# Fused adaLN attention and mixture-of-experts block: the place of a tile's statistics and of the division of q

## The edit

In the projection stage the statistics of tile i + 2 are computed by VectorE just ahead of phi of q of tile i; before, those of tile i + 1 stood at the start of tile i's work, behind phi of q of tile i - 1. In dense steps 10 to 13 `normalise_q(i + 2)` stands directly behind the scaling of s and the first block slots of the step, ahead of `add_attention(i + 1)` and `norm_2(i + 1)`; before, it stood at the end of the step. The number of instructions on the engines is the same.

```diff
             def next_norm(i, b):
-                statistics(i, xq[:, i, :])
                 modulate(i, xq[:, i, :], mods[:, CA, b, :], mods[:, SA, b, :])
...
-            def tile(i, b, d=None, row=None, gates=(), wo=None):
+            def tile(i, b, d=None, row=None, gates=(), wo=None, ahead=True):
                 next_norm(i + 1, b)
...
                 rest_of_hT(i + 1)
+                if ahead:
+                    statistics(i + 2, xq[:, i + 2, :])
                 phi_q(i)
...
             rest_of_hT(1)
+            dve.wait_ge(x_in[2], 16)
+            statistics(2, xq[:, 2, :])
             phi_q(0)
-            dve.wait_ge(x_in[2], 16)
             dve.wait_ge(sb_in, 16)
             tile(1, 0, B, SB)
...
             tile(TB - 3, 0, gates=(0,))
-            tile(TB - 2, 0, gates=(1,))
+            tile(TB - 2, 0, gates=(1,), ahead=False)
...
             dve.wait_ge(x_in[3], 16)
-            tile(TB - 1, 1, wo=0)
+            statistics(TB, xq[:, TB, :])
+            tile(TB - 1, 1, wo=0, ahead=False)
...
                 scale_up(i)
                 for s in a:
                     block_slot(s)
+                if i + 2 < NT:
+                    normalise_q(i + 2)
                 if i + 1 < NT:
                     add_attention(i + 1)
                     norm_2(i + 1, [lambda s=s: block_slot(s) for s in b])
...
                 if i == LAST_STEP:
                     gate_y(BLOCKS - 1)
-                if i + 2 < NT:
-                    normalise_q(i + 2)
                 rest_of_s(i)
...
             normalise_q(0)
+            statistics(TB + 1, xq[:, TB + 1, :])
             next_norm(TB + 1, 1)
```

## What the kernel has to compute

```python
mod = (silu(c) @ wmod).reshape(B, 6, 1, -1)
sa, ca, ga, sb, cb, gb = (mod[:, j] for j in range(6))   # ga, gb: magnitude floored at 0.25
h = layernorm(x) * (1 + ca) + sa
q, k, v = elu(h @ Wq.T) + 1, elu(h @ Wk.T) + 1, h @ Wv.T   # 16 heads of 32
kv = einsum('bhtd,bhte->bhde', k, v)
z = 1 / (einsum('bhtd,bhd->bht', q, k.sum(axis=2)) + 1e-6)
x = x + ga * (einsum('bhtd,bhde,bht->bhte', q, kv, z) @ Wo.T)
h = layernorm(x) * (1 + cb) + sb
combine = normalised weights of the top 2 of 8 experts, from softmax(h / norm(h) @ router_w)
x = x + gb * sum_e combine[:, e] * (h @ Wa[e] @ Wb[e])
```

## Baseline

| | before |
|---|---|
| median of 3 runs | 436.25 us (435.78 to 436.43) |
| the profiled execution's own time | 436.27 us |
| span in the profile | 434.4 us |
| TensorE (PE) busy | 406.6 us, 94% |
| VectorE (DVE) busy | 340.6 us, 78% |
| ScalarE (ACT) busy | 161.5 us, 37% |
| GpSimd (POOL) busy | 185.8 us, 43% |
| mean granted TensorE clock | 0.996 |

### One profiled run, no edit

The page is one execution under the profiler, slowest core; times in us unless marked ns, Lnnn a source line. Parts: engine busy times, 40 slices in busy tenths (PEclk is TensorE's granted clock), DMA queues, the critical chain, the costliest instruction groups (busy, mean ns, idle before and its releaser), DMA issues.

```text
span 434.4 us, 6883 instructions
## 1 busy us (share of the span) xinstructions
PE 406.6 (94%) x2131; PEld 326.1 (75%) x2131; DVE 340.6 (78%) x738; ACT 161.5 (37%) x338; POOL 185.8 (43%) x225
## 2 busy tenths in 40 slices
PE   5999999899999999999998898979999999999996
PEld 2578777787778888888766676767887887877876
DVE  6778878878598999999999988887637637637796
ACT  1836555334323432332343251134443443442101
POOL 0044443433554654674660423172374374462211
PEclk9999999999999999999999899999999999999999
DMA  7999200000131032211222930035145145142934
GB/s 275 387 388 394 105 0 0 0 2 0 33 129 48 26 48 27 34 42 24 50 45 49 372 42 5 24 75 147 42 154 150 49 151 171 28 137 78 365 139 146
DMA packets 26225, 47.60 MB, mean 110 GB/s; under 512 B 6541, under 2 KB 6925, under 8 KB 26192
## 3 DMA queue, kind: packets, MB, share of 16 engines
q1 hardware_dynamic: 20848, 34.82, 25.4%
q0 software_dynamic: 4192, 10.26, 8.1%
q10 hardware_dynamic: 1152, 2.10, 1.3%
HBM read 36.51 MB, written 12.50 MB: 113 GB/s over the span
## 4 chain that ended last, share of the span: by engine, by line
PE 44%; DVE 28%; issue 11%; ACT 7%; POOL 5%; DMA 4%; ACTq 0%; SPq 0%; POOLq 0%; DVEq 0%
PE bank L1512 13%; PE bank L1682 4%; PE bank L1750 3%; DMA x_blk<-h_rows,meta_blk 3%; PE bank L1723 3%; PE bank L1724 2%; DVE bn L1006 2%; DVE den L1135 2%; ACT hT_hi L710 2%; DVE h L1025 2%; DVE q_ksum L1133 2%; PE bank L1673 2%; DVE xq L1154 2%; PE bank L1759 2%; PE bank L1760 2%
## 5 line engine op out<-in xcount | busy, mean ns | idle before, releaser
L1512 PE MATMUL bank<-w_hi,hT_hi 128*128 128x512 f32 x192 | 56.4, 415 | 0.0
L1512 PE MATMUL bank<-w_lo,hT_hi 128*128 128x512 f32 x192 | 51.8, 391 | 0.1
L1512 PE MATMUL bank<-w_hi,hT_lo 128*128 128x512 f32 x192 | 51.7, 391 | 0.0
L524 POOL TENSOR_SCALAR var_eps<-mean_var 128x1 f32<-128x1 f32 x24 | 14.9, 619 | 80.8 <-DVE mean_var L1009 80.2
L1512 PEld LDWEIGHTS bank<-w_lo,hT_hi 128*128 128x128 f32 x192 | 36.0, 188 | 8.6 <-DVE w_lo L1034 0.5
L1512 PEld LDWEIGHTS bank<-w_hi,hT_lo 128*128 128x128 f32 x192 | 36.0, 188 | 8.2 <-DVE hT_lo L1030 0.3
L622 POOL DMA_INDIRECT parts<-y_blk,meta_blk x23 | 23.8, 1035 | 40.5 <-DVE y_blk L1257 36.8
L1512 PEld LDWEIGHTS bank<-w_hi,hT_hi 128*128 128x128 f32 x192 | 33.4, 189 | 6.1 <-issue 1.4
L545 POOL TENSOR_TENSOR k_acc<-k_acc,k_sb 128x512 f32<-128x512 f32 x14 | 24.3, 1738 | 24.0 <-DVE k_sb L1060 24.0
L1025 DVE SCALAR_TENSOR_TENSOR h<-h,rstd,mods 128x512 f32<-128x512 f32 x24 | 24.6, 1023 | 9.8 <-POOL rstd L526 9.4
L614 POOL DMA_INDIRECT x_blk<-h_rows,meta_blk x23 | 23.8, 1033 | 15.0 <-DMA meta_blk<-slots 9.5
(11 more groups left out here) (225 smaller groups left out, 1004.6 us busy)
## 6 DMA issues: line engine op xcount, KB each, us to landing
xq<-x SPq DMA_DIRECT2D x18, 256.0 KB, 4.1
wmod_raw<-wmod SPq DMA_DIRECT2D x4, 1024.0 KB, 15.0
part<-parts SPq DMA_DIRECT2D x16, 256.0 KB, 5.4
out<-xq SPq DMA_DIRECT2D x15, 256.0 KB, 2.6
wmod_raw<-wmod SPq DMA_DIRECT2D x4, 512.0 KB, 5.3
wo_f<-wo SPq DMA_DIRECT2D x2, 1024.0 KB, 11.0
wa_raw<-wa SPq DMA_DIRECT2D x1, 2048.0 KB, 17.0
xq<-x SPq DMA_DIRECT2D x1, 2048.0 KB, 19.6
```

The costliest lines, as they stand in the source:

```text
L1512: last = mm(dst, part[:, cols(k)], w_of(k), start=(part is hi and w_of is w_hi_of and k == 0), stop=(part is passes[2][0] and w_of is pass ...
```

## A guess before measuring

TensorE, busy 94% of the span, was taken as the bound, so only its waits count: -1.4 - 1.9 + 0.9 + 2.1 + 0.3 = 0.0 us, giving no change, 436.2 us, range 434.8 to 437.5.

## Measured

Slower: a run takes 0.8% more time than it did.

| | before | after |
|---|---|---|
| median of 6 runs | 436.41 us (435.78 to 436.71) | 439.43 us (438.82 to 440.85) |
| ratio after / before, 95% interval | | 1.008 (1.0068 to 1.0092) |
| span in the profile | 434.4 us | 437.7 us |
| TensorE busy | 406.6 us | 408.8 us |
| mean granted TensorE clock | 0.996 | 0.987 |

The change makes the kernel 3.0 us slower, outside the forecast range of 434.8 to 437.5 us.

What follows compares the result with a forecast made beforehand.

Steps and rivals of the forecast that it cites:

- The earlier statistics: Last tile behind the projection loop: removes TensorE's longest wait for h, -1.4 us; h comes no sooner in the loop's tiles.
- TensorE's waits for qz: Dense steps 11, 12 and 13: three waits of 0.64 us each vanish, -1.9 us; the one ahead of the loop stays.
- In step 10, h comes late: Dense step 10, no gap on VectorE: h(11) 2.1 us later, delaying ScalarE's square, weight copies and xT_blk, +2.1 us.
- half a microsecond of the division sticks out: Dense steps 11 to 13: about 0.5 us does not fit VectorE's gap; upT_lo holds TensorE, +0.9 us in three steps.
- a gather's DMA in step 13: Dense step 13: the gather's DMA may take back another 0.3 us.
- The strongest way to the other side: Step 10's delay grows through later gathers, every block slot slips half a microsecond: 437.8 us; chance of slower 0.29.

## Review

### Why the prediction of no change was wrong

The main cause of the 3.0 us is the division of q placed ahead of the second normalisation in dense step 10. Moved there alone, with everything else as before, it made the kernel 2.8 us slower (439.49 us against 436.70). Measured from TensorE, it delays h of tile 11 by its whole length, 2.56 us; ScalarE's square of h stands ahead of the copies that the first routed block needs, so TensorE's wait for xT_blk, ScalarE's copy of that block, grows from 2.4 to 5.0 us; and in that wait TensorE's granted clock falls to half, which costs 1.35 us more before it is back. When matmuls that nothing reads filled the wait, the changed kernel took 437.64 us in place of 439.43. Nor did the gain that was forecast for steps 11 to 13 come: there 1.9 us of TensorE's waits went and 2.1 us of others came.

Point by point:

- *The earlier statistics take 1.4 us out of TensorE's wait for h behind the loop, and nothing in the loop.* Right within 0.2 us. The longest wait for h went from 1.4 to 0.8 us, TensorE ran 1.36 us ahead at 79 us, and with the statistics moved alone the kernel was 1.1 us faster.
- *TensorE's waits for qz, the divided q, vanish in steps 11 to 13, 1.9 us.* The waits did vanish, the profile after lists none. (The fourth, 0.4 us ahead of the loop, which the change doesn't touch, is missing too in this profile.) But no time was gained by it, as other waits in the same steps took it back, as told below.
- *In step 10, h comes late and TensorE waits through ScalarE's square: 2.1 us.* This is the step that failed. The path was the right one, but its price was mis-sized twice: in the two profiles the step cost TensorE 3.91 us, as it went from 1.10 us ahead of the kernel before to 2.81 us behind. The wait grew by 2.56 us and not by 2.1 (which the forecast worked out as 2.6 less 0.4, so 2.2 by its own terms). GpSimd's gathers, which were to hide 0.4 us of the delay, hid nothing in the end: free of them, GpSimd began on the variance 0.27 us behind the start of the instruction that makes it, where it had been 0.60, but its addition of epsilon then took 0.79 us, where it had taken 0.47. And the forecast let the price end with the wait. TensorE, which stood still for 5 us, came back at half clock, a term that the forecast left out: 1.35 us by the trace, 1.8 us between the changed kernel with and without the filled wait. The Trainium skill, "TensorE: Matmul & The Clock Gate", part 1 on the clock gate, says that "the default state is throttled, and activity releases the throttle", with 1.2 and 2.4 GHz as the two levels. The trace agrees: 0.50 granted behind the idle stretch, 1.00 again after some microseconds of matmuls.
- *In steps 11 to 13 half a microsecond of the division sticks out and holds TensorE for 0.9 us through upT_lo, which VectorE makes for a routed block, and 0.3 us more through a gather's DMA in step 13.* Right in kind, too small: 2.1 us of waits in place of 1.2. The waits for upT_lo in these steps went from nothing to 1.26 us, 0.41 to 0.43 in each. Those for gathered blocks rose by 0.8 us, from 1.0 to 1.8, and nearly all of that in step 11 (0.3 to 1.0), not in step 13 (0.4 to 0.5); which gather's path made the difference was not isolated. With the 1.9 us for qz the forecast had these steps gain 0.7 us; in the two profiles everything behind step 10 cost 0.46 us instead. With the division of step 10 put back and its wait filled, so that the clock stayed up, the kernel took 435.95 us, against 435.13 with the statistics moved alone; but they ran on different chips, on which the kernel before differed by 0.5 us (436.70 and 436.22), so the loss by these moves is 0.3 to 0.8 us, the gain for qz included.
- *The strongest way to the other side: a slip that grows through later gathers, 437.8 us.* The side was right, the route a minor part of it, and the 437.8 us follow from no sum: from the transposition of h in step 10 to the last matmul the lag grew only from 2.81 to 3.27 us.

Added up from the runs: 1.1 us gained by the statistics, 2.8 lost by step 10, 0.3 to 0.8 lost by steps 11 to 13, which gives 2.0 to 2.5 us of the measured 3.0. The remaining 0.5 to 1.0 us was not isolated; it is of the size by which the runs of one kernel here differ.

### What to carry to other kernels

Before work is moved ahead of a chain on one engine, follow that chain to the end through every engine's program order: here an operation of ScalarE and a gather of GpSimd, neither with any need for q, stood behind the same late value. Look for the step in which the engine has no idle gap to take the moved work, since the one step out of four without a gap made most of the loss. A wait that is taken away is a gain only if no other wait in the same step takes its place. And price a wait that grows on TensorE with the clock that it may lose, not by its length alone: here that was 1.35 us on a wait of 5.0 us, and 2.3 us in the kernel with the division moved in step 10 alone; a wait that can't be shortened may be cheaper when filled, as here by 1.8 us.

### What the runs showed of the hardware that was not expected

The clock does not need a 5 us wait to fall, and it does not always fall. With the statistics moved alone TensorE waited 2.5 us in step 10 and the granted clock stayed at 1.00; with the division put back in step 10 alone it waited 2.43 us at almost the same time, and the clock fell to 0.69 and 0.88 in the two stretches from 288 to 296 us. The kernel before and the one with the division moved in step 10 alone run the same instructions up to step 10; behind the same wait of 1.44 us, for the logits near 245 us, the clock fell to 0.65 in the 4 us from 244 us in the profile of the one and stayed at 1.00 in that of the other.

Executions of one kernel differ in the same way. Of 31 executions of the kernel before on one chip, the five with a mean granted clock of 0.999 took 434.95 to 435.41 us and the four with 0.991 or 0.992 took 437.37 to 437.66 us; of the others, 21 had 0.995 or 0.996 and took 435.72 to 436.89 us, and one had 1.000 and took 436.25 us. So the clock goes along with most of the spread of 2.7 us, which is almost as large as the effect of this change. The Trainium skill says in the same part of "TensorE: Matmul & The Clock Gate" that the number of slow matmuls is "run-variable". That agrees with these executions, whose mean granted clock was 0.991 to 1.000.
